# The first 24 sends of tokens to their slots: paced by the row groups of the output convolution

### What is the reference?

```python
x = x + _L0_conv_ref(_ln_c(x), ...)   # 3x3 conv to q, k, v; 7x7 neighbourhood attention; 3x3 output conv; skip
t = _to_tokens(x)                     # 4608 tokens of 128 channels
t = t + _L0_ffn_ref(_ln_t(t), ...)    # 8 experts, each token goes to its best 2

def _L0_ffn_ref(x, gate_w, w1, b1, w2, b2, ln_g, ln_b):
    x_norm = _layernorm(x, ln_g, ln_b)
    xf = x_norm.reshape(B * S, D)
    probs = jax.nn.softmax(xf @ gate_w, axis=-1)
    dispatch_w, expert_idx = jax.lax.top_k(probs, TOP_K)
    combine = jnp.sum(jax.nn.one_hot(expert_idx, E, dtype=xf.dtype) * dispatch_w[..., None], axis=1)
    out = jnp.zeros_like(xf)
    for e in range(E):
        h = jax.nn.gelu(xf @ w1[e] + b1[e], approximate=False)
        out = out + combine[:, e:e + 1] * (h @ w2[e] + b2[e])
    return x + out.reshape(B, S, D)
```

### What does the change do?

For its first 15 moves, each move now waits for one more `out_step` than the move before it (21 for the first, 35 for the fifteenth); before, only the first one waited, for 21. The planned distance between moves goes from 1.3 to `OC / STEPS` = 2.07, from the same planned start, 44.4.

```diff
         def send_paced(engine, move):
-            if move == 0:
-                engine.wait_ge(out_step, STEPS * 7)
-
-        following, loads = follow(Lead(judge_at, 2, (OC * 7 - 0.2, OC * 11 - 0.2), 2, END, 0, OC * 7 + 1.0, 1.3), x_ready, send_paced)
+            if move < STEPS * (NT - 7):
+                engine.wait_ge(out_step, STEPS * 7 + move)
+
+        following, loads = follow(Lead(judge_at, 2, (OC * 7 - 0.2, OC * 11 - 0.2), 2, END, 0, OC * 7 + 1.0, OC / STEPS), x_ready, send_paced)
```

### What does the profiler show before the change?

The page is one execution under the profiler, slowest core; times in us unless marked ns, Lnnn a source line. Parts: engine busy times, 40 slices in busy tenths (PEclk is TensorE's granted clock), DMA queues, the critical chain, the costliest instruction groups (busy, mean ns, idle before and its releaser), DMA issues. The chain is left out here.

```text
span 1808.2 us, 32545 instructions
## 1 busy us (share of the span) xinstructions
PE 1436.5 (79%) x10176; PEld 1319.5 (73%) x10176; DVE 981.8 (54%) x2723; ACT 782.7 (43%) x2082; POOL 521.8 (29%) x691
## 2 busy tenths in 40 slices
PE   3899989999948999457999987984587568369991
PEld 2899989999947999335999977984377334258880
DVE  7555557886435345356556663432733687654562
ACT  4211234443338777254444454752622443444440
POOL 2300037674133555400000021334000000446655
PEclk7899999999968999778999998997688779679995
DMA  7000001112113543100000001431000000024442
GB/s 253 15 1 1 4 13 27 27 27 83 51 44 109 170 107 101 50 8 1 1 0 1 1 17 34 148 91 53 0 1 0 1 1 0 28 78 122 130 116 73
DMA packets 101758, 89.90 MB, mean 50 GB/s; under 512 B 12360, under 2 KB 93908, under 8 KB 100704
## 3 DMA queue, kind: packets, MB, share of 16 engines
q1 hardware_dynamic: 90080, 64.28, 11.7%
q0 software_dynamic: 11520, 23.62, 4.4%
HBM read 46.43 MB, written 36.70 MB: 46 GB/s over the span
## 5 line engine op out<-in xcount | busy, mean ns | idle before, releaser
L1281 POOL DMA_INDIRECT slots<-U,m_slot_at x180 | 176.4, 980 | 530.3 <-DVE m_slot_at L1196 364.6
L1022 PE MATMUL m_pre<-m_xg,m_own 128*128 128x128 f32 x1888 | 258.4, 281 | 22.3 <-ACT m_h L1112 11.1
L1022 PEld LDWEIGHTS m_pre<-m_xg,m_own 128*128 128x128 f32 x1888 | 237.2, 197 | 27.0 <-issue 24.6
L1112 ACT ACTIVATE m_h<-m_pre,m_own 128x128 f32<-128x128 f32 x572 | 164.4, 378 | 61.6 <-PE m_pre L1022 53.8
L1538 PE MATMUL at_mixed<-at_v,at_probs 128*128 128x130 f32 x1296 | 178.2, 276 | 3.1 <-DVE at_normed L1636 2.3
L1538 PEld LDWEIGHTS at_mixed<-at_v,at_probs 128*128 128x128 f32 x1296 | 173.4, 192 | 7.7 <-ACT at_probs L1600 3.6
L1600 ACT ACTIVATE at_probs<-at_scores 128x384 f32<-128x384 f32 x216 | 105.2, 491 | 146.3 <-PE at_scores L1554 144.6
L1613 DVE TENSOR_REDUCE at_peaks<-at_sampled 128x1 f32<-128x512 f32 (+1 forms) x180 | 112.9, 636 | 59.3 <-PE at_sampled L1521 58.7
L1290 POOL DMA_INDIRECT U<-results,m_slot_at x108 | 103.9, 962 | 131.0 <-DMA results<-m_y 66.6
L1034 PE MATMUL m_out<-out_a,m_h 128*128 x744 | 100.5, 279 | 0.5 <-issue 0.5
L1049 PE MATMUL m_turned<-params_sb,U 128*128 128x128 f32 x108 | 23.0, 333 | 91.0 <-DVE U L1266 67.9
(11 more groups left out here) (354 smaller groups left out, 3506.4 us busy)
## 6 DMA issues: line engine op xcount, KB each, us to landing
m_x_in<-slots SPq DMA_DIRECT2D x62, 256.0 KB
results<-m_y SPq DMA_DIRECT2D x62, 256.0 KB
slots<-zeros SPq DMA_DIRECT2D x3, 2048.0 KB, 13.2
l_queries<-l_parts SPq DMA_DIRECT2D x256, 18.0 KB, 1.8
slots<-U,m_slot_at POOLq DMA_INDIRECT x180
X<-in_x SPq DMA_DIRECT2D x4, 576.0 KB, 5.5
out<-X SPq DMA_DIRECT2D x12, 192.0 KB
in_a<-in_w SPq DMA_DIRECT2D x1, 2064.0 KB, 8.1
```

Source lines behind the costliest of these rows:

```text
L1022: last = pe.matmul(pre[n % 2][:, c * 128:(c + 1) * 128], own[n % RING][:, c * 128:(c + 1) * 128], xg[n % RING][:, :], start=True, stop=True)
L1112: last = act.activation(h[n % HELD][:, c * 128:(c + 1) * 128], pre[n % 2][:, c * 128:(c + 1) * 128], act_func, bias=own[n % RING][:, HID + ...
L1281: pool.indirect_dma_start(slots[b], bass.IndirectOffsetOnAxis(ap=slot_at[b][k][:, n:n + 1], axis=0), tokens[b][:, n, :], None).then_inc(la ...
```

### How long did it take before?

| quantity | value |
|---|---|
| time, median of 3 runs | 1815.44 us (1813.77 to 1815.87) |
| profiled execution, its own time | 1810.06 us |
| profiled execution, span | 1808.2 us |
| mean granted TensorE clock | 0.897 of full speed |
| PE / DVE / ACT / POOL busy | 79% / 54% / 43% / 29% |
| `L1281 POOL DMA_INDIRECT slots<-U,m_slot_at`, all three mixtures | 180 instructions, 176.4 us |

### Faster or slower?

The edit hardly moved the run time (-0.44%).

| | before | with the change |
|---|---|---|
| time, median of 5 | 1815.44 us (1813.24 to 1817.98) | 1807.91 us (1804.63 to 1809.08) |
| profiled execution, its own time / span | 1810.06 / 1808.2 us | 1807.91 / 1805.9 us |

The ratio is 0.9956, with a 95% interval of 0.9941 to 0.9971: 7.5 us faster. The order of instructions differs on GpSimd alone: 16 moves stand ahead of the barrier and 8 behind it, 24 and none before.

What follows compares the result with a forecast made beforehand. The prediction took one late ScalarE copy, held up by the moves, to bound the convolution's end. Minus 16 (layer), plus 12.7 (late moves), plus 1.5 (lower clock) gave about minus 2 us: 1813 us, range 1804 to 1824.

Steps and rivals of the forecast that it cites:

- A late copy, not TensorE's work, bounds the layer's end, and the moves make it late: End of output convolution: TensorE judges the last tile by 498.5 us, ScalarE copies at 517.27, 1.5 us after the moves end.
- The moves hold ScalarE up: ScalarE's copy of the last judged tile, after 28.73 us idle, was read as held by the 24 back-to-back moves.
- The layer ends 13 to 18 us earlier: End of the convolution layer, before near 535.5: copy near 499 if ScalarE is free at once, else near 504.5.
- a copy held until the paced moves stop, near 504.5: ScalarE's copy if freed only when the moves pause, after moves 0 to 12 stop at about 503.
- The 8 moves behind the barrier cost 12.7 us: Before the experts: 8 moves take 10.1 us, plus 2.6, so the first slot load goes out 12.7 us after the barrier.
- Their start behind the barrier and the landing, estimated at 2.6 us: POOL's start and the landing, 2.6 us on top of the late moves' 10.1, before the first slot load.
- The experts begin at the lower clock, 1 to 2 us: Start of the experts: TensorE, idle during the late moves, begins at the lower clock, costing 1 to 2 us.
- About minus 2 us, 1813: Whole kernel: minus 16 for the layer, plus 12.7 for late moves, plus 1.5 for the clock; 1813 us predicted.
- the 1825 that was given for a copy held almost as long as before: Strongest opposing case: layer ends only 3 us earlier, late moves cost 12.7, about 1825 us; no chance of its own.
- The weight on a slower or equal outcome: Chances for the whole kernel's time: same 0.35, slower 0.29, against faster 0.36.

### Why was the prediction right, and which terms were off?

The main cause, by the runs: indirect moves that GpSimd sends back to back, one every 1.27 us, delay TensorE's signals (semaphore updates) to the other engines, the longer the series goes on the more. Before the change, ScalarE waited 18.78 us for a judged tile that TensorE had finished, and the convolution's last tile stood behind that copy. With pauses in the series the copy starts 0.04 us after the matmuls; the layer ends 18.27 us earlier. The moves end later in return, and the experts, which need all 24, lose 11.33 us of that gain. The time fell by 7.5 us, from 1815.44 to 1807.91.

Point by point:

- *A late copy, not TensorE's work, bounds the layer's end, and the moves make it late.* Right. With 16 instead of 24 moves in an unpaced series, the other 8 sent behind the barrier, the copy came 22.75 us after the first move instead of 31.79, 2.60 us after the sixteenth ended. With all 24 moves ahead of the barrier and a memset on GpSimd as the only pause between them, it came 0.03 us after the judging was done. With a quarter of the bytes in each move it was as late as before (33.24 us).
- *The moves hold ScalarE up.* The engine was wrong. It is TensorE whose signals come late, whoever waits for them. The trace of the kernel before also holds the times at which semaphores rise, which its rows do not show. The signal of the judged tile rises at 517.25, 18.76 us after its matmuls end at 498.49, and ScalarE's copy follows within 0.02 us. The convolution's own signals lag too: by at most 0.02 us for the matmuls up to 491.45, then by 0.97, 2.18, 6.18 and 11.05 us for those that end at 493.07, 494.73, 496.36 and 497.80. So the signals still come through while the moves go on, but later and later. Late loading of instructions is no rival: between 495 and 522 the only DMA packets in that trace are those of the moves.

  The last mixture, which the change leaves alone, shows the delay on VectorE as well. The timeline of the kernel before, where 26 moves in a row go out from 1557.50 and the last one starts at 1589.36:

```profile
1569.42 0.74 PE L1000 MATMUL m_turned<-m_counted,ones 128*128 128x96 bf16 x12
1576.60 0.17 DVE L1187 TENSOR_SCALAR m_tiles_of<-m_turned 128x8 f32<-128x8 f32 x1 [7.29 <-remote]
1579.49 3.09 PE L991 MATMUL m_turned<-judge,X 128*128 128x136 f32 x12 [9.33 <-DVE m_slot_at L1196]
1589.22 0.51 ACT L1062 ACTIVATE m_rows<-m_turned 128x408 f32<-128x408 f32 x1 [16.07 <-remote]
1589.36 0.96 POOL L1281 DMA_INDIRECT slots<-U,m_slot_at  x1 [0.30 <-issue]
```

  VectorE reads the rank 6.44 us after its matmuls end, with eleven more moves to come. The twelve judging matmuls make two tiles; the first is done at 1581.22, and ScalarE copies it 8.00 us later, while the series still runs. The Trainium skill, Perfetto Trace Analysis, section Tensor Engine Instruction (MATMUL, LD_WEIGHTS), says that the end of a matmul in the profile is estimated, and that the signal leaves only once the result's memory has acknowledged the write. By that, the row of a matmul can't show a late signal; the trace agrees: the judging's row ends at 498.49 and its semaphore rises at 517.25. Whether the result or only the signal was late in between, no run here tells.
- *The layer ends 13 to 18 us earlier* (16 in the sum). Mis-sized: 18.27. The sum allowed for a copy held until the paced moves stop, near 504.5; it wasn't held at all.
- *The 8 moves behind the barrier cost 12.7 us.* Measured 11.33, with the change and also when only the plan's distance was changed. The eight moves took 9.81 us of it. Their start behind the barrier and the landing, estimated at 2.6 us, cost 1.49: the first move came 2.25 us after the layer's last addition and the first slot load 1.28 after the last move's end, where it had taken 2.04 from that addition to the load.
- *The experts begin at the lower clock, 1 to 2 us.* This term is not there: from the experts' first transposed tile to their tenth (at 561.13 before and at 552.43 after) it took 22.65 and 22.56 us. The experts began with the same slow transposes before the change (0.47 us, 0.48 after, 0.27 later): the granted clock was 0.50, the lower of its two levels, from 537.5 to 543.5 before and from 529.87 to 535 after. Before the change it had been 1.00 from 531 to 537, in which TensorE ended the convolution and then stood still for 2.54 us at the barrier.
- *About minus 2 us, 1813.* The sum is minus 6.94 in the trace (-18.27 + 11.33), and minus 7.5 us in the time; 1807.91 lies in the range of 1804 to 1824, which stopped short of the 1825 that was given for a copy held almost as long as before. Three terms were off on the same side, so nothing cancelled by luck. The weight on a slower or equal outcome came from the chance that paced moves hold the copy as long; they don't.

The Trainium skill, SBUF — State Buffer, section Who interferes with whom, states that DMA never contends with a compute engine. Taken beyond the memory's ports it would have made the moves harmless to TensorE and left only their 11.33 us of cost, with a time near 1827, an estimate. The runs differ from that reading, and the measurement decides: DMAs sent by GpSimd without a pause held a TensorE signal back by 18.76 us, and cutting their bytes to a quarter did not end that.

### What carries over to other kernels?

When an engine waits long on "remote" for something that TensorE's rows show as done, look at what GpSimd is sending at that time: a series of indirect DMAs without pauses can be what draws the wait out. Spread such a series where others depend on TensorE's signals; a pause of 1 us in every 2 was enough, and tying each send to a step of TensorE gives such pauses. It also corrects itself: with the change, the step that the ninth move waits for was computed at 493.06 and signalled at 495.34, held by the eight moves before it, and the ninth move went out only then. Count what the spreading costs at the far end as well: here 11.33 of 18.27 us went back because the consumer needs the last move.

### What did the runs show that I had not expected?

TensorE itself stalls too. Before the change its convolution ran without a gap until 501 us, beside twelve unpaced moves, and then began to stall, though all 27 matmuls of that tile are in the trace. With pauses between the moves, by the change or by the memset, the same tile runs with no gap over 0.15 us. Two of the stalled rows in the timeline of the kernel before, whose idle time was ended by nothing that the profile shows:

```profile
505.36 0.34 PE L621 MATMUL l_scores<-high,wqkv_low 128*128 128x384 f32 x1 [1.76 <-issue]
...
508.16 0.48 PE L621 MATMUL l_scores<-high,wqkv_low 128*128 128x384 f32 x1 [2.09 <-issue]
```

The granted clock fell with it. The windows of the kernel before, then of the kernel after, with the columns stretch, length, busy time and instructions of PE, PEld, DVE, ACT and POOL, granted clock, DMA share and GB/s:

```profile
498.00:515.00 17.00, 7.34 (x32) 5.43 (x30) 0.00 (x0) 0.00 (x0) 12.74 (x15) 0.75 0.15 50
515.00:526.00 11.00, 0.45 (x8) 0.48 (x9) 7.08 (x34) 6.68 (x16) 0.79 (x1) 0.50 0.04 13
```

```profile
496.00:506.00 10.00, 6.51 (x47) 6.13 (x46) 7.49 (x35) 7.00 (x17) 4.41 (x5) 0.92 0.10 34
```

In the 17 us from 498 neither VectorE nor ScalarE did anything, and DMA was busy for 0.15 of its time; after the change both work in the stretch that answers to it. The clock falls with the change as well, to 0.50 from 505 to 511, behind 3.47 us in which TensorE waits for the rank. The last mixture still sends its moves in a row (in the kernel before, ScalarE copied a judged tile 8.00 us late there); pacing it was not tried.
